# Gated attention with routed experts: q's low half made on GpSimd, the router's logits copied by ScalarE

**Profiler page.** The page is one execution under the profiler, slowest core; times in us unless marked ns, Lnnn a source line. Parts: engine busy times, 40 slices in busy tenths (PEclk is TensorE's granted clock), DMA queues, the critical chain, the costliest instruction groups (busy, mean ns, idle before and its releaser), DMA issues. The chain is left out here.

```text
span 1597.3 us, 49206 instructions
## 1 busy us (share of the span) xinstructions
PE 1403.9 (88%) x16250; PEld 1185.2 (74%) x16251; DVE 1095.7 (69%) x2254; ACT 926.4 (58%) x1686; POOL 761.7 (48%) x878
## 2 busy tenths in 40 slices
PE   3888888888888788669799999999999999999996
PEld 1566666666666566559688898888888889888885
DVE  4788888888888888769555555555555555555553
ACT  2566666667676767427455555555555555555553
POOL 2444444444454545227545454544545445454454
PEclk9899999999999999859899999999999999999998
DMA  3344344443444434500383332323233232232322
GB/s 130 100 118 120 114 119 117 118 117 117 117 121 118 117 117 122 150 10 0 134 280 60 48 49 43 51 46 48 46 46 50 46 49 47 45 49 46 49 46 40
DMA packets 94581, 134.16 MB, mean 84 GB/s; under 512 B 11056, under 2 KB 72656, under 8 KB 93456
## 3 DMA queue, kind: packets, MB, share of 16 engines
q1 hardware_dynamic: 67024, 94.86, 19.9%
q0 software_dynamic: 27456, 37.77, 14.7%
HBM read 73.61 MB, written 52.69 MB: 79 GB/s over the span
## 5 line engine op out<-in xcount | busy, mean ns | idle before, releaser
L1299 PE MATMUL pe_h<-xe_T,we_sb 128*128 128x256 f16 x3408 | 420.2, 273 | 12.4 <-issue 10.1
L1313 PE MATMUL pe_y<-we_sb,h_hl 128*128 x3408 | 418.2, 273 | 1.4 <-DVE h_hl L1367 1.4
L1364 DVE TENSOR_TENSOR sq_sb<-r_sb 128x512 f32<-128x512 f32 x284 | 195.9, 690 | 317.9 <-ACT r_sb L1259 310.2
L1299 PEld LDWEIGHTS pe_h<-xe_T,we_sb 128*128 x3408 | 332.5, 98 | 57.2 <-issue 18.0
L1313 PEld LDWEIGHTS pe_y<-we_sb,h_hl 128*128 128x128 f16 x3408 | 332.7, 98 | 40.2 <-issue 1.7
L1207 POOL DMA_INDIRECT rows_in<-xn_rows,idx_st x146 | 147.9, 1013 | 369.7 <-PE pe_x L1280 315.2
L1217 POOL DMA_INDIRECT out_rows<-y_sb,idx_st x142 | 246.2, 1734 | 46.8 <-issue 43.1
L1259 ACT ACTIVATE r_sb<-pe_h 128x512 f32<-128x512 f32 x284 | 167.6, 590 | 162.4 <-PE pe_h L1299 161.3
L1367 DVE TENSOR_TENSOR h_hl<-sq_sb,h_hl 128x512 f16<-128x512 f32 x284 | 196.6, 692 | 23.0 <-ACT h_hl L1263 3.6
L1263 ACT ACTIVATE h_hl<-r_sb 128x512 f16<-128x512 f32 x284 | 179.0, 630 | 21.2 <-ACT r_sb L1259 3.4
L1249 ACT ACTIVATE y_sb<-pe_y,p_st 128x256 f32<-128x256 f32 x142 | 67.2, 473 | 176.3 <-PE pe_y L1313 165.8
(11 more groups left out here) (151 smaller groups left out, 2250.5 us busy)
## 6 DMA issues: line engine op xcount, KB each, us to landing
wp_raw<-in_w SPq DMA_DIRECT2D x64, 256.0 KB, 4.2
w_split<-wp_s SPq DMA_DIRECT2D x64, 256.0 KB, 3.1
we_sb<-w_split SPq DMA_DIRECT2D x8, 2048.0 KB, 8.3
xg<-in_x SPq DMA_DIRECT2D x18, 512.0 KB, 5.9
cg<-in_ctxT SPq DMA_DIRECT2D x18, 512.0 KB, 6.7
out_rows<-x SPq DMA_DIRECT2D x64, 128.0 KB, 2.5
xn_rows<-xn SPq DMA_DIRECT2D x64, 128.0 KB, 1.7
vw<-vw SPq DMA_DIRECT2D x32, 192.0 KB, 2.7
```

The source lines that it names most:

```text
L1299: i = pe.matmul(ps_h[:, c % 2, half * MT:(half + 1) * MT], weights(v, w, ci * F + f * P, P), xT[:, b, a, ci], start=(ci == 0 and w == 0 an ...
L1313: i = pe.matmul(ps_y[:, b, s, 0:D], h_hl[:, c % HR, a, half * MT + s * P:half * MT + (s + 1) * P], weights(v, w, at, D), start=(c == 0 and ...
L1364: dve.tensor_tensor(sq_sb[:, c % 2], r_sb[:, c % 2], r_sb[:, c % 2], ALU.mult).then_inc(sq_done, 1)
```

**Timings so far.**

| what | before |
|---|---|
| time, median of 3 (lowest to highest) | 1598.71 us (1598.16 to 1599.7) |
| the profiled execution's own time; its span | 1599.14 us; 1597.3 us |
| granted TensorE clock, mean | 0.962 |
| busy in the whole span: PE, DVE, ACT, POOL | 1403.9, 1095.7, 926.4, 761.7 us |
| busy in 100 to 580 us (attention): PE, DVE, ACT, POOL | 397.84, 419.63, 330.92, 233.73 us |
| one logits copy on DVE (L884) | 155 ns |
| GpSimd's low half of 128x1024 (L352) | 2135 ns |
| TensorE's wait for the logits copy ahead of L677, in 100 to 580 us | 29.1 us |
| start of the heads' output on DVE (L855) in one group of four steps | 329.86, 338.78, 349.15, 359.32, 368.10 us |

**Task.**

```python
x = x + tanh(g_xattn) * attn(layernorm(x), ctx)      # q = ln(x) @ Wq.T + bq; k, v from ctx; window 16; @ Wo.T + bo
xf = layernorm(x)
logits = xf @ w_g.T                                  # (8192, 8)
top_logits, top_idx = top_k(logits, 2); p = softmax(top_logits)
h = square(relu(buf_e @ c_fc[e]))                    # buf_e: the tokens of expert e, capacity 2560
x = x + tanh(g_ffn) * sum_k p_k * (h @ c_proj[e])[its row]
```

**Patch.** The low half of q is no longer made by VectorE from PSUM. ScalarE writes, behind q's high half, a second, full copy with the bias to `full`, and GpSimd subtracts the high half from it. The copy of the logits to SBUF is moved from VectorE, where it stood behind the residual, to the end of ScalarE's step, behind the weights' piece; there it waits for the last residual too. `heads_of_q` stays on VectorE.

```diff
--- before.py
+++ after.py
@@ -347,9 +347,11 @@
             def low_part(k, r, part):
 
                 g = (r // 4) % 2
-                pool.wait_ge(full_done, gcnt(k, r, 2) - (1 if part == 0 else 0))
+                pool.wait_ge(full_done, gcnt(k, r, 3) - 2 + (0, 1, None, 2)[part])
                 if part == 0:
                     pool.tensor_tensor(xT_hl[:, 1], full[:, :, :], xT_hl[:, 0], ALU.subtract).then_inc(xT_lo, 1)
+                if part == 1:
+                    pool.tensor_tensor(q_hl[:, 1], full[:, :, :], q_hl[:, 0], ALU.subtract).then_inc(q_lo, 1)
                 if part == 3:
                     pool.tensor_tensor(vw[:, g, 1, 1], full[:, :, :].rearrange("p a (b d) -> p (a b) d", d=D), vw[:, g, 1, 0],
                                        ALU.subtract).then_inc(v_lo, 1)
@@ -378,6 +380,7 @@
             low_part(0, 0, 0)
             rstd_in(0, 4)
             split_c(0, 0)
+            low_part(0, 0, 1)
             low_part(0, 0, 3)
             pool.wait_ge(init_act, 2)
             pool.tensor_scalar(gx_s[:, :], gtanh[:, 0:1], 1.0 / WA, None, ALU.mult)
@@ -406,7 +409,7 @@
                         if not isint(k) or r >= 4:
                             pool.wait_ge(x1_done, cnt(k, r - 3))
                         add_xb(k, r + 4)
-                if r % 4 in (0, 3) and has_next(k, r):
+                if r % 4 != 2 and has_next(k, r):
                     low_part(k, r + 4, r % 4)
                 if r % 4 == 1 and ahead(k, r):
                     rstd_in(k, r + 7)
@@ -428,10 +431,15 @@
             def keep_full(k, r, part):
 
                 if part > 0:
-                    act.wait_ge(xT_lo, gcnt(k, r))
+                    act.wait_ge(xT_lo if part == 1 else q_lo, gcnt(k, r))
                 elif not isint(k) or r >= 4:
                     act.wait_ge(v_lo, gcnt(k, r - 4))
-                act.activation(full[:, :, :], ps_g[:, :, :], ACT.Copy).then_inc(full_done, 1)
+                if part != 1:
+                    i = act.activation(full[:, :, :], ps_g[:, :, :], ACT.Copy)
+                else:
+                    for c in range(DC):
+                        i = act.activation(full[:, c], ps_g[:, c], ACT.Identity, bias=bq_s[:, c:c + 1])
+                i.then_inc(full_done, 1)
 
             def prep(k, r, part):
                 g = (r // 4) % 2
@@ -448,6 +456,7 @@
                     for c in range(DC):
                         i = act.activation(q_hl[:, 0, c], ps_g[:, c], ACT.Identity, bias=bq_s[:, c:c + 1])
                     i.then_inc(q_hi, 1)
+                    keep_full(k, r, 1)
                 if part == 2:
                     act.wait_ge(k_ps, gcnt(k, r))
                     act.activation(kT[:, g, 0, :, :, KPAD:KS], ps_g[:, :, :].rearrange("p c (b s) -> p c b s", b=GB), ACT.Copy).then_inc(k_hi, 1)
@@ -478,6 +487,12 @@
                     act.wait_ge(xn2_out[b], 16 * (4 * k + r // 2))
                     act.wait_ge(x2T_ps, cnt(k, r - 2))
                 act.activation(xn2[:, b], x1[:, b], ACT.Identity, bias=shift2[:, 0:1], scale=rstd2[:, 0:1]).then_inc(xn2_done, 1)
+
+            def keep_logits(k, r):
+                act.wait_ge(lg_ps, cnt(k, r))
+                if valid(k, r, -2):
+                    act.wait_ge(x1_done, cnt(k, r + 2))
+                act.activation(logits[:, bass.ds(8 * k + r, 1)].rearrange("p a e -> p (a e)"), ps_m[:, D:D + E], ACT.Copy).then_inc(lg_done, 1)
 
             def high_piece(k, r):
 
@@ -527,6 +542,8 @@
                         norm_out(k, r + 5)
                 if valid(k, r, 0):
                     high_piece(k, r)
+                if valid(k, r, 3):
+                    keep_logits(k, r - 3)
 
             weights(0, 0)
             schedule(act, step)
@@ -741,14 +758,6 @@
                     i = dve.bn_aggr(mv[:, b], stat[:, b])
                 i.then_inc(dve_ln, 1)
 
-            def low_q(k, r):
-
-                dve.wait_ge(q_hi, gcnt(k, r))
-                for c in range(DC):
-                    i = dve.scalar_tensor_tensor(out=q_hl[:, 1, c], in0=ps_g[:, c], scalar=bq_s[:, c:c + 1], in1=q_hl[:, 0, c],
-                                                 op0=ALU.add, op1=ALU.subtract)
-                i.then_inc(q_lo, 1)
-
             def heads_of_q(k, r, heads):
 
                 g = (r // 4) % 2
@@ -806,7 +815,6 @@
             dve.wait_ge(dve_ln, 3)
             dve.wait_ge(shift_done, 1)
             aggregate_in(0, 4)
-            low_q(0, 0)
             heads_of_q(0, 0, range(V4))
             low_k(0, 0)
             dve.wait_ge(bias_ps, 1)
@@ -878,10 +886,6 @@
 
             def aggregate2(k, r):
                 dve.bn_aggr(mv2[:, :], stat2[:, :]).then_inc(st2_done, 1)
-
-            def keep_logits(k, r):
-                dve.wait_ge(lg_ps, cnt(k, r))
-                dve.tensor_copy(logits[:, bass.ds(8 * k + r, 1)].rearrange("p a e -> p (a e)"), ps_m[:, D:D + E]).then_inc(lg_done, 1)
 
             def step(k, r):
 
@@ -908,15 +912,11 @@
                     take_o(k, r)
                 if r % 4 == 1 and ahead(k, r):
                     aggregate_in(k, r + 7)
-                if r % 4 == 1 and has_next(k, r):
-                    low_q(k, r + 4)
                 if r % 4 == 2 and has_next(k, r):
                     low_k(k, r + 4)
                     heads_of_q(k, r + 4, (2, 3))
                 if valid(k, r, 1):
                     residual(k, r - 1)
-                if valid(k, r, 3):
-                    keep_logits(k, r - 3)
                 if valid(k, r, 1):
                     stats2(k, r - 1)
                 if r % 4 == 0 and ahead(k, r):
```

**Forecast.** Each step was taken as bound by a ring through TensorE, ScalarE and VectorE. Terms: -0.95 + 0.15 + 0.7 + 0.3 + 0.15 = +0.35 us a group; some 15 groups about +5, trimmed to +4: 1603 us, 1591 to 1611.

**Outcome.** Run time went up by 2.9%.

| | before | after |
|---|---|---|
| time, median (lowest to highest) | 1598.43 us (1597.6 to 1599.7), 4 runs | 1646.6 us (1641.68 to 1647.47), 4 runs |
| ratio, 95% interval | | 1.0294 [1.0272, 1.0316] |
| the profiled execution's own time; its span | 1599.14; 1597.3 us | 1647.47; 1645.6 us |
| granted TensorE clock, mean | 0.962 | 0.932 |
| first and last start of the heads' output | 53.38, 661.8 us | 55.03, 710.57 us |

The kernel became 48 us slower. From the first to the last start of the heads' output it is 655.54 us instead of 608.42, 47 us more: the loss lies in the attention loop, and the experts' stage is as it was.

The account below looks back on a forecast made before the run.

Parts of the forecast that it names:

- VectorE's relief in step 1 saves 0.95 us: Attention loop, once in four steps: q's low half off VectorE starts the low pT earlier, about 0.95 us won.
- A ring of heads' output, TensorE's transposes, ScalarE's copy and VectorE's low pT closes the step: Attention loop, each batch's step: heads' output starts earlier only if this closed chain of three engines does; no size of its own.
- GpSimd has room for 2.1 us, and its later router statistics cost 0.15 us: GpSimd in the attention loop: it can take q's subtraction, 2.1 us; its delayed router statistics lose perhaps 0.15 us a group.
- The logits' copy at the end of ScalarE's step delays TensorE, +0.7 us from step 0 to 1: Step 0 to 1: ScalarE copies logits only after its weight piece, so TensorE's router-input transposes start later, +0.7 us.
- From step 3 to 0 the same costs 0.3 us: Step 3 to the next 0: the transposes move from 362.52 to about 364.6; slack takes most, leaving +0.3 us.
- From step 2 to 3 the copy costs 0.15 us: Step 2 to 3: the logits' copy on ScalarE waits for the residual as before and adds 0.15 us.
- If slack swallows the logits' delay, the gain is left: 1589 us: Strongest case for faster: transposes' delay vanishes in two steps, leaving 0.95 us gain, 0.3 us loss; about -10 us, 1589 us.

**Why the prediction was wrong.**

The prediction said +4 us (1603 us, 1591 to 1611); measured were 1646.6 us, ratio 1.0294 [1.0272, 1.0316]. The direction was forecast as the likelier one, the size was missed more than tenfold (48 us against 4), and one term made nearly all of the miss.

**The main cause.** The low half of q, put on GpSimd, makes the router's statistics late, and with them a chain of work on three engines that ends in a longer wait of TensorE and a lower clock behind it. GpSimd's queue in step 1 has to hold q's low half (2.14 us), the layer norm's statistics and its low half of the weights' piece, one after the other, so the router's statistics of step 2 come late. ScalarE waits 3.65 to 4.08 us for them, instead of 1.95, in front of exp and k's high half; VectorE waits 0.72 to 1.27 us for k's high half, instead of not at all, and its second pair of masked copies of q then meets GpSimd's next piece and takes 2.30 us instead of 1.41. The residual comes 6.00 us instead of 4.21 us after the heads' output, the logits come after it, and TensorE, which transposes the router's input only then, sits idle for 3.46 us instead of 1.54. Behind that its granted clock is lower (in one group 0.55 instead of 1.00) and everything up to the heads' output takes 8.06 us instead of 5.49. Of the 4.64 us that step 2 to 3 grew in each group, 2.06 us are the later transposes and 2.57 us the slower TensorE. With the layer norm's statistics alone made one step later the ratio falls from 1.0294 to 1.0051; with TensorE's idle time alone filled by matmuls whose result is never read it falls to 1.0113, although the residual stays late; with q's low half alone moved and the logits left on VectorE it is 1.0244. The logits' copy alone moved to ScalarE costs 1.0139, a smaller second loss.

By halves, the prediction gave the move of q's low half -0.95 + 0.15 us a group, about -12 us in 15 groups, and the move of the logits +0.7 + 0.3 + 0.15 us, about +17 us. Measured alone, the first cost 40 us (1638.0 against 1597.87 us) and the second 23 us (1620.99 against 1597.87 us).

The steps of the prediction:

- *VectorE's relief in step 1 saves 0.95 us.* Right in kind, too small: step 1 to 2 fell by 1.68 us. (The prediction's own times for the low pT, 344.19 and 343.1, give 1.1 us.) The low pT came 1.31 us sooner after the heads' output, and the first pair of masked copies took 1.41 us instead of 1.89, since GpSimd's addition of the bias no longer ran beside it. That was overlooked.
- *A ring of heads' output, TensorE's transposes, ScalarE's copy and VectorE's low pT closes the step.* Not in step 2 to 3: the low pT was done 1.80 us before TensorE began the heads' matmuls even before the change (356.55 to 358.35), and 4.90 us after it (379.93 to 384.83). TensorE's order behind the transposes of the router's input closed that step.
- *GpSimd has room for 2.1 us, and its later router statistics cost 0.15 us.* This is the step that failed. GpSimd was busy 48% of the span before the change, and its idle time says nothing about what stands behind a new entry in its order. The prediction gave the delay 0.15 us and no path. It left out that ScalarE's exp and k's high half stand behind the statistics, that the masked copies would be pushed into GpSimd's next piece, and that TensorE, kept waiting by a residual that is 1.79 us later, would fall to its lower clock. Of the 4.64 us by which step 2 to 3 grew, the prediction had 0.30 at most (this term and the 0.15 us below).
- *The logits' copy at the end of ScalarE's step delays TensorE, +0.7 us from step 0 to 1.* Right in kind: +0.40 us, and +0.51 us with the logits alone moved.
- *From step 3 to 0 the same costs 0.3 us.* The mean measured -0.01 us, but not because slack took the delay: in the mean 8 of 14 groups became 0.63 us shorter and 6, those at the end of a pass of the loop, 0.82 us longer. That the two cancel is chance.
- *From step 2 to 3 the copy costs 0.15 us.* With the logits alone moved the transposes came 0.28 us later, and that step grew by 0.78 us, as TensorE's clock fell in more groups. The price of a longer wait was taken to be the wait alone.
- *If slack swallows the logits' delay, the gain is left: 1589 us.* This way to the other side did not come about.

Before the change the clock had already fallen in 2 of 14 groups behind the 1.54 us wait; the prediction did not look at that step's spread (10.2 us mostly, about 11.8 us in those two). Step 3 to 0 had it too: 10.3 to 10.7 us at a clock of 0.83 or 0.84 in 6 groups, mostly 8.8 us in the others. Both were a warning. The Trainium skill, in "TensorE: Matmul & The Clock Gate", Part 1, says that the array's clock is gated down to 1.2 GHz by idleness and released by activity. The traces agree: 0.55 behind the idle stretch of step 2 to 3, 1.00 with the same stretch filled.

**What to carry to other kernels.**

Before work goes to an engine with idle time, follow what stands behind it in that engine's order, to the first operation that another engine waits for; here a 2 us subtraction delayed four sub-microsecond statistics, and these the whole loop. If the delay ends in a TensorE wait, price the matmuls behind it at the lower clock as well; the second price was the larger one here (2.57 against 2.06 us). And a queue can often be mended by order alone: moving four statistics one step later took the ratio from 1.0294 to 1.0051.

**What the runs showed of the hardware.**

- In the kernel after, one masked copy of VectorE (128x2048 float16, SBUF to SBUF) takes 0.745 us alone and up to 1.645 us beside a GpSimd subtraction, which itself takes 1.52 us instead of 1.16. With the subtraction held back until the copies were done, all 64 copies took 0.743 to 0.753 us. The Trainium skill, "SBUF — State Buffer", section "Who interferes with whom", says that VectorE in a two-port mode and GpSimd lock one pair of ports against each other, whole instructions at a time; the trace fits, as both operations took longer side by side and neither did apart; that the copies ran in such a mode, and the lock itself, no run here shows.
- How often TensorE's clock fell behind its wait ahead of the router's transposes in step 3 rose with the idle time. A long passage (over 6 us from those transposes to the heads' output, 5.3 us at full clock) came in 2 of 14 groups at 1.54 us (before), in 11 at 2.57 us (GpSimd's piece held back) and in all 14 at 3.25 and 3.46 us (q's low half alone, and both parts). At 1.83 us it was 6 groups with the logits alone moved and 2 with the statistics made later, so the idle time alone does not settle it.
